# Latent attention: one row maximum over two score banks, two banks for the second scores

### Which function is being tuned?

```python
def _L0_attn_b_ref(x, Wq_d, bq_d, W_qk, b_qk, Wkv_d, bkv_d, Wv_u, bv_u, Wo, bo):
    C_q = x @ Wq_d + bq_d                       # 12 wide
    C_kv = x @ Wkv_d + bkv_d                    # 4 wide, shared by all heads
    q = (C_q @ W_qk + b_qk).reshape(b, s, NUM_HEADS, KV_LAT)
    scores = jnp.einsum('bqhd,bkd->bhqk', q, C_kv) / jnp.sqrt(jnp.asarray(KV_LAT, x.dtype))
    attn = jax.nn.softmax(scores, axis=-1)
    V = (C_kv @ Wv_u + bv_u).reshape(b, s, NUM_HEADS, HEAD_DIM)
    out = jnp.einsum('bhqk,bkhd->bqhd', attn, V).reshape(b, s, NUM_HEADS * HEAD_DIM)
    return out @ Wo + bo

x = x + _L0_attn_a_ref(_layernorm(x), ...)      # causal, 32 heads of 16
x = x + _L0_ffn_ref(_layernorm(x), ...)
x = x + _L0_attn_b_ref(_layernorm(x), ...)      # latent, above
x = x + _L0_ffn_ref(_layernorm(x), ...)
x = x + _L1_attn_a_ref(_layernorm(x), ...)      # state-space scan
x = x + _L1_ffn_ref(_layernorm(x), ...)
x = x + _L1_attn_b_ref(_layernorm(x), ...)      # causal, grouped keys
x = x + _L1_ffn_ref(_layernorm(x), ...)
```

### What does the change do?

For the latent attention alone, a row maximum now reads two adjacent banks (two tiles) in one instruction; first scores go in pairs of tiles into banks 0 and 1 or 2 and 3, and a pair is issued ahead of every second second-score tile. Second scores have banks 4 and 5 in turn, where they had three; values take bank 6; turned maxima and turned outputs share bank 7, with waits between them. The lead of 28 tiles is now 6 + 8 pairs, and the places of the turnings, the copy and the normalization are counted in pairs; the output is turned at the third group of four tiles instead of the second. The causal attentions have the values that they had.

```diff
+        self.pair = 1 if causal else 2
+        self.seconds = (2, 3) if causal else (4, 2)
+        self.value_bank, self.max_bank, self.out_bank = (5, 6, 7) if causal else (6, 7, 7)
+
+    def first_bank(self, u, j=0):
+        return self.pair * (u % 2) + j
+
+    def second_bank(self, i):
+        return self.seconds[0] + i % self.seconds[1]
...
-LEAD = {True: 8, False: 12}
-TURN_AT, COPY_AT, NORM_AT = 2, 3, 8
+LEAD = {True: 8, False: 6}
+TURN_AT = {True: 2, False: 1}
+COPY_AT = {True: 3, False: 2}
+NORM_AT = {True: 8, False: 6}
+OUT_AT = {True: 1, False: 2}
...
 def attend_tensor(pe, m, a, stacks_ready, values_ready):
     firsts, seconds = max_tiles(a), key_tiles(a)
-    n1, n2 = len(firsts), len(seconds)
+    n1, n2 = len(firsts) // a.pair, len(seconds)
+    turned = {"maxima": 0, "outputs": 0}
...
         if u >= 2:
             pe.wait_ge(a.maxed, u - 1)
...
+        for j, tile in enumerate(firsts[a.pair * x:a.pair * x + a.pair]):
+            bank = m.bank[:, a.first_bank(u, j), :]
...
     def turn_maxima(hg):
...
+        if a.max_bank == a.out_bank and turned["outputs"]:
+            pe.wait_ge(a.normed, turned["outputs"])
...
     def shifted_scores(i):
...
-        if i >= 3:
-            pe.wait_ge(a.exped, i - 2)
+        if i >= a.seconds[1]:
+            pe.wait_ge(a.exped, i - a.seconds[1] + 1)
...
     def turn_output(hg):
...
+        if a.max_bank == a.out_bank:
+            pe.wait_ge(a.m_copied, turned["maxima"])
...
-        ahead(i + lead)
+        if i % a.pair == 0:
+            ahead(i // a.pair + lead)
         shifted_scores(i)
         kt = seconds[x].block
         if x + 1 == keys_upto(a, kt):
             n = NT * hg + kt
             if n >= 1:
                 values(n - 1)
-            if n >= 5 and kt == 1:
+            if hg >= 1 and kt == OUT_AT[a.causal]:
                 turn_output(hg - 1)
...
 def attend_vector(dve, m, a):
     firsts = max_tiles(a)
-    n1 = len(firsts)
+    n1 = len(firsts) // a.pair
...
+        bank = a.first_bank(u)
+        if a.pair == 2:
+            scores = m.bank[:, bank:bank + 2, :]
+        else:
+            scores = m.bank[:, bank, tile.all()].rearrange("p (g n) -> p g n", g=tile.heads)
         dve.wait_ge(a.scored, u + 1)
-        dve.tensor_reduce(m.mx[:, hg % 2, v:v + tile.heads],
-                          m.bank[:, u % 2, tile.all()].rearrange("p (g n) -> p g n", g=tile.heads), AX.X,
-                          ALU.max).then_inc(a.maxed, 1)
+        dve.tensor_reduce(m.mx[:, hg % 2, v:v + a.pair * tile.heads], scores, AX.X, ALU.max).then_inc(a.maxed, 1)
```

More of the change, by code:

```diff
@@ L563, in attend_tensor @@
     firsts, seconds = max_tiles(a), key_tiles(a)
-    n1, n2 = len(firsts), len(seconds)
+    n1, n2 = len(firsts) // a.pair, len(seconds)
+    turned = {"maxima": 0, "outputs": 0}
     def scores(u):
         hg, x = divmod(u, n1)
-        tile = firsts[x]
         if x == 0:
@@ L573, in scores @@
             pe.wait_ge(a.maxed, u - 1)
[L574 to L581, removed]
+        for j, tile in enumerate(firsts[a.pair * x:a.pair * x + a.pair]):
+            bank = m.bank[:, a.first_bank(u, j), :]
+            for g in range(tile.g, tile.g + tile.heads):
+                at = tile.columns(g)
+                qt = tile.block
+                mm = pe.matmul(bank[:, at], a.q(GRP * hg + g)[0:a.rows[0]][:, qt * P:(qt + 1) * P],
+                               a.k(GRP * hg + g)[0:a.rows[0]][:, 0:tile.width], start=True, stop=not a.causal)
+                if a.causal:
+                    mm = pe.matmul(bank[:, at.stop - P:at.stop], m.identb[:, :], m.maskS[:, :],
+                                   start=False, stop=True)
         mm.then_inc(a.scored, 1)
@@ L589, in turn_maxima @@
             pe.wait_ge(a.m_copied, hg)
+        if a.max_bank == a.out_bank and turned["outputs"]:
+            pe.wait_ge(a.normed, turned["outputs"])
         for qt in range(NT):
-            mm = pe.transpose(m.bankb[0:2 * GRP, 6, qt * P:(qt + 1) * P], m.mp[:, hg % 2, qt, :],
+            mm = pe.transpose(m.bankb[0:2 * GRP, a.max_bank, qt * P:(qt + 1) * P], m.mp[:, hg % 2, qt, :],
                               m.identb[:, :])
         mm.then_inc(a.m_turned, 1)
+        turned["maxima"] += 1
     def shifted_scores(i):
@@ L601, in shifted_scores @@
             pe.wait_ge(a.m_placed, 32 * (hg + 1))
-        if i >= 3:
-            pe.wait_ge(a.exped, i - 2)
+        if i >= a.seconds[1]:
+            pe.wait_ge(a.exped, i - a.seconds[1] + 1)
         for g in range(tile.g, tile.g + tile.heads):
             at = tile.columns(g)
-            mm = pe.matmul(m.bank[:, 2 + i % 3, at], a.k(GRP * hg + g)[0:a.rows[1]][:, kt * P:(kt + 1) * P],
+            mm = pe.matmul(m.bank[:, a.second_bank(i), at], a.k(GRP * hg + g)[0:a.rows[1]][:, kt * P:(kt + 1) * P],
                            a.q(GRP * hg + g)[0:a.rows[1]][:, lo:S], start=True, stop=not a.causal)
             if a.causal:
-                mm = pe.matmul(m.bank[:, 2 + i % 3, at.start:at.start + P], m.identb[:, :], m.maskT[:, :],
+                mm = pe.matmul(m.bank[:, a.second_bank(i), at.start:at.start + P], m.identb[:, :], m.maskT[:, :],
                                start=False, stop=True)
@@ L622, in values @@
                 if tile.block == kt:
-                    mm = pe.matmul(m.bank[32 * g:32 * g + 32, 5, lo:S], a.v(GRP * hg + g, kt),
+                    mm = pe.matmul(m.bank[32 * g:32 * g + 32, a.value_bank, lo:S], a.v(GRP * hg + g, kt),
                                    a.probs[:, (n2 * hg + x) % SLOTS, tile.columns(g)], start=(kt == 0),
@@ L631, in turn_output @@
             pe.wait_ge(a.normed, hg)
+        if a.max_bank == a.out_bank:
+            pe.wait_ge(a.m_copied, turned["maxima"])
         for qt in range(NT):
-            mm = pe.transpose(m.bank[:, 7, qt * P:(qt + 1) * P], a.ost[:, hg % 2, qt * P:(qt + 1) * P],
+            mm = pe.transpose(m.bank[:, a.out_bank, qt * P:(qt + 1) * P], a.ost[:, hg % 2, qt * P:(qt + 1) * P],
                               m.ident[:, :])
         mm.then_inc(a.o_turned, 1)
+        turned["outputs"] += 1
     def ahead(u):
@@ L639, in ahead @@
             scores(u)
-        if u % n1 == TURN_AT and n1 < u < n1 * (NG + 1):
+        if u % n1 == TURN_AT[a.causal] and n1 < u < n1 * (NG + 1):
             turn_maxima(u // n1 - 1)
@@ L662, in attend_vector @@
     firsts = max_tiles(a)
-    n1 = len(firsts)
+    n1 = len(firsts) // a.pair
     def maximum(u):
         hg, x = divmod(u, n1)
-        tile = firsts[x]
+        tile = firsts[a.pair * x]
         v = GRP * tile.block + tile.g
+        bank = a.first_bank(u)
[3 more added lines that the diff above has]
+            scores = m.bank[:, bank, tile.all()].rearrange("p (g n) -> p g n", g=tile.heads)
         dve.wait_ge(a.scored, u + 1)
-        dve.tensor_reduce(m.mx[:, hg % 2, v:v + tile.heads],
-                          m.bank[:, u % 2, tile.all()].rearrange("p (g n) -> p g n", g=tile.heads), AX.X,
-                          ALU.max).then_inc(a.maxed, 1)
+        dve.tensor_reduce(m.mx[:, hg % 2, v:v + a.pair * tile.heads], scores, AX.X, ALU.max).then_inc(a.maxed, 1)
     def split_maxima(hg):
@@ L686, in copy_maxima @@
             dve.wait_ge(a.m_placed, 32 * (hg - 1))
-        dve.tensor_copy(m.mT[:, hg % 2, :], m.bankb[0:2 * GRP, 6, 0:S]).then_inc(a.m_copied, 1)
+        dve.tensor_copy(m.mT[:, hg % 2, :], m.bankb[0:2 * GRP, a.max_bank, 0:S]).then_inc(a.m_copied, 1)
     def normalize(hg):
-        sums = m.bank[:, 7, :].rearrange("p (t g e) -> p t g e", t=NT, g=GRP)
+        sums = m.bank[:, a.out_bank, :].rearrange("p (t g e) -> p t g e", t=NT, g=GRP)
         recip = m.recip[:, :].rearrange("p (t g) -> p t g", g=GRP)
@@ L705, in ahead @@
             split_maxima(u // n1)
-        if u % n1 == COPY_AT and n1 < u < n1 * (NG + 1):
+        if u % n1 == COPY_AT[a.causal] and n1 < u < n1 * (NG + 1):
             copy_maxima(u // n1 - 1)
@@ L713, in attend_vector @@
         ahead(i + lead)
-        if i % n1 == NORM_AT and i > n1:
+        if i % n1 == NORM_AT[a.causal] and i > n1:
             normalize(i // n1 - 1)
@@ L726, in copy_output @@
             act.wait_ge(a.o_turned, hg - 1)
-        act.activation(a.ost[:, hg % 2, :], m.bank[:, 5, :], ACT.Copy).then_inc(a.o_copied, 1)
+        act.activation(a.ost[:, hg % 2, :], m.bank[:, a.value_bank, :], ACT.Copy).then_inc(a.o_copied, 1)
     for i in range(n2 * NG):
@@ L734, in attend_scalar @@
             act.wait_ge(a.valued, slot_free(a, i))
-        act.activation(a.probs[:, i % SLOTS, tile.all()], m.bank[:, 2 + i % 3, tile.all()], ACT.Exp,
+        act.activation(a.probs[:, i % SLOTS, tile.all()], m.bank[:, a.second_bank(i), tile.all()], ACT.Exp,
                        scale=a.scale).then_inc(a.exped, 1)
```

### What does the profiler show before the change?

How to read it: one execution, slowest core, us unless ns; L and a number is a source line. 1 busy time by engine, 2 the same in 40 slices (tenths; PEclk the granted TensorE clock), 3 DMA queues, 4 the chain that set the end, 5 groups by cost and what they waited for, 6 DMA issues and landing times.

```text
span 3888.2 us, 40409 instructions
## 1 busy us (share of the span) xinstructions
PE 3271.3 (84%) x14532; PEld 1428.8 (37%) x14576; DVE 2478.2 (64%) x3473; ACT 1499.2 (39%) x2567; POOL 1084.8 (28%) x784
## 2 busy tenths in 40 slices
PE   0997897689978977899789778998997777998999
PEld 0442332244522322345224223452242234544444
DVE  7646549966465489754564897555647974553654
ACT  0343534413435354224362542252625422433523
POOL 5010007850100068501000585001014851101010
PEclk6898998998989989989899899898998998989999
DMA  4220001122200011132000111320001104022020
GB/s 132 78 70 10 1 1 43 44 71 85 70 10 1 1 43 44 60 95 70 10 1 0 44 43 44 111 71 10 1 1 44 43 17 105 13 66 72 9 63 12
DMA packets 140965, 166.19 MB, mean 43 GB/s; under 512 B 50141, under 2 KB 100057, under 8 KB 140633
## 3 DMA queue, kind: packets, MB, share of 16 engines
q1 hardware_dynamic: 140761, 163.48, 13.1%
HBM read 109.82 MB, written 11.27 MB: 31 GB/s over the span
## 4 chain that ended last, share of the span: by engine, by line
PE 57%; DVE 23%; issue 6%; ACT 5%; DMA 4%; SPq 2%; POOL 2%; another core or an unknown queue 1%; DVEq 0%; ACTq 0%; POOLq 0%
DVE banks L1436 7%; PE banks L577 7%; PE banks L623 7%; DVE row_max L670 5%; PE banks L606 5%; PE banks L1277 4%; PE banks L1079 4%; PE banks L1215 4%; PE banks L920 3%; PE banks L774 3%; DMA arena<-in_wo 3%; DVE arena L1445 2%; PE banks L409 2%; PE banks L1069 2%; DVE arena L1436 2%
## 5 line engine op out<-in xcount | busy, mean ns | idle before, releaser
L670 DVE TENSOR_REDUCE row_max<-banks 128x1 f32<-128x512 f32 (+3 forms) x1216 | 761.0, 657 | 244.4 <-PE banks L580 151.0
L735 ACT ACTIVATE arena<-banks 128x512 f32<-128x512 f32 (+1 forms) x1216 | 658.9, 578 | 587.3 <-PE banks L609 356.3
L1277 PE MATMUL banks<-arena,ident 128*128 128x512 f32 x1024 | 542.6, 669 | 189.6 <-POOL arena L1362 114.7
L388 POOL TENSOR_SCALAR ln_rstd<-ln_mean_var 128x1 f32<-128x1 f32 x112 | 42.4, 379 | 2110.8 <-DVE ln_mean_var L344 2110.8
L577 PE MATMUL banks<-arena 128*128 128x512 bf16 (+4 forms) x1500 | 519.9, 371 | 114.3 <-DVE arena L976 39.8
L1376 POOL TENSOR_TENSOR arena<-arena 128x1024 f32<-128x1024 f32 x172 | 404.0, 2360 | 372.2 <-DMA arena<-state_rows 281.7
L1347 ACT ACTIVATE banks<-arena,A 128x511 f32<-128x511 f32 x512 | 331.7, 681 | 441.6 <-DVE banks L1436 298.0
L606 PE MATMUL banks<-arena 128*128 128x512 bf16 (+4 forms) x1528 | 466.4, 335 | 20.6 <-ACT arena L735 12.3
L1277 PEld LDWEIGHTS banks<-arena,ident 128*128 128x128 f32 x1024 | 206.3, 211 | 516.6 <-issue 209.4
L577 PEld LDWEIGHTS banks<-arena 96*128 96x128 bf16 (+1 forms) x1536 | 156.0, 102 | 503.6 <-DVE row_max L670 358.6
L623 PE MATMUL banks<-arena 128*32 128x512 f32 (+3 forms) x3072 | 327.3, 498 | 1.3
(11 more groups left out here) (187 smaller groups left out, 4434.6 us busy)
## 6 DMA issues: line engine op xcount, KB each, us to landing
arena<-arena SPq DMA_DIRECT2D x312, 128.0 KB
arena<-state_rows SPq DMA_DIRECT2D x64, 512.0 KB, 5.1
arena<-in_W_inT SPq DMA_DIRECT2D x8, 2048.0 KB, 11.7
arena<-in_W_outT SPq DMA_DIRECT2D x4, 2048.0 KB, 11.6
arena<-in_x SPq DMA_DIRECT2D x4, 1024.0 KB, 5.8
arena<-in_wq SPq DMA_DIRECT2D x4, 1024.0 KB, 5.6
arena<-in_wk SPq DMA_DIRECT2D x4, 1024.0 KB, 7.9
arena<-in_wv SPq DMA_DIRECT2D x4, 1024.0 KB, 10.0
```

The lines of the kernel that those rows point to most:

```text
L670: dve.tensor_reduce(m.mx[:, hg % 2, v:v + tile.heads], m.bank[:, u % 2, tile.all()].rearrange("p (g n) -> p g n", g=tile.heads), AX.X, ALU ...
L735: act.activation(a.probs[:, i % SLOTS, tile.all()], m.bank[:, 2 + i % 3, tile.all()], ACT.Exp, scale=a.scale).then_inc(a.exped, 1)
L1277: mm = pe.matmul(m.bank[:, 6, :], m.ident[:, :], m.prod(u)[:, x, :], start=False, stop=(k == 3 and x == 1))
```

### What were the times without the change?

| | |
|---|---|
| median of three runs | 3899.44 us |
| the profiled execution, time | 3889.94 us |
| its span | 3888.2 us |
| TensorE busy | 3271.3 us (84%) |
| VectorE busy | 2478.2 us (64%) |
| ScalarE busy | 1499.2 us (39%) |
| row maxima (all attentions), L670 | 1216 recorded, 761.0 us, 657 ns mean |
| exponentials, L735 | 1216 recorded, 658.9 us, 578 ns mean |
| granted TensorE clock, mean | 0.921 of full |

### What was predicted before the run?

No engine was full: VectorE and TensorE wait on each other in the latent attentions. Opening and steady savings less the closing's cost gave 1.0 to 3.5 us each, 4 to 14 in all, likeliest 10: 3889 us, range 3874 to 3904.

### Faster or slower?

Change in run time: -0.49%.

The kernel takes 3876.68 us (median of four runs, 3875.64 to 3882.34) beside 3897.28 us before (four runs, 3893.03 to 3900.65): 20.6 us less, ratio 0.9951, 95% interval 0.9933 to 0.9968. The profiled execution took 3876.29 us, its span is 3874.6 us.

The account below looks back on a forecast made before the run.

Parts of the forecast that it names:

- pairing gives VectorE's chain slack: Latent attention, score tiles: pairing was to give slack to VectorE's chain, which works 2.48 us on four tiles and waits 0.82.
- Opening: First 28 tiles, only scores and maxima: 0.69 to 0.60 us a tile, 2.5 us less a latent attention.
- Steady stretch: Head groups go from 14.38 to 13.65 us, four tiles staying at 3.31; 4.4 us less a latent attention, or 1.9.
- the border's waits: Head-group border in the steady stretch: 1.00 us of waiting, to be hidden except about 0.4 for the output's turning.
- The doubt: Steady stretch: exponentials 0.49 us apart save 0.7 us a head group, 0.59 apart only 0.3.
- the better case: Steady stretch with exponentials 0.49 us apart: 0.7 us less a head group, 4.4 us over six and a quarter.
- Closing: Seven groups of four tiles without first scores: 2.40 us becomes 2.89 for lack of the third bank, 3.4 us more.
- The way to a slower kernel: Exponentials 0.59 us apart and no opening gain, so the closing outweighs: 6 us more, 3905 us; slower had chance 0.15.

### Why was the prediction right in its direction, and what it mis-sized?

First scores are the products that VectorE reduces to row maxima, second scores those that ScalarE takes the exponential of. The opening of a latent attention ends at its first second score, the steady stretch at its last row maximum, and the closing at its last normalization. Tiles go in groups of four with their value products, and a head group has four such groups.

**The main cause.** The kernel became faster because first scores have four banks in place of two, so that TensorE can issue them while VectorE is behind. With unpaired tiles and nothing else altered, going from four first-score banks to two took the kernel from 3861.8 to 3899.7 us (from 0.9924 to 1.0021 of the kernel before on the same chips), the opening from 17.0 to 20.5 us and a steady head group from 13.25 to 14.13. From the first first-score to the addition, one latent attention was 133.4 us before; giving up the third second-score bank made it 136.5, the later places of the turnings and the normalization (with the shared bank) 135.3, the two further first-score banks 125.4, issuing and signalling in pairs 130.1, and one maximum over two banks 129.2. Each of these adds one thing to the one before it; other orders were not tried, so how far one step's worth depends on another is not shown.

**It was the pairing, said the prediction; it was the banks.** The forecast held that pairing gives VectorE's chain slack. The slack came, but this step named the wrong cause: it lies in the two further banks that the pairs brought with them, and the pairing by itself costs. Two single maxima in place of the one over two banks left the head group at 13.74 us, beside 13.75 with the one; and with the four banks but no pairing at all the kernel took 3861.8 us, where the changed kernel takes 3876.7. Two first scores in a row put the first second score of four tiles 0.44 us behind the value products and not 0.23, and the exponentials' chain starts later by that; four tiles take 3.31 us paired and 3.10 unpaired. Without pairing, TensorE waited for row maxima for 57.7 us over the opening and the steady stretch of one attention with two banks, and for 28.9 with four. The Trainium skill, Perfetto Trace Analysis, section "Matmuls", has independent matmul groups rotate through different banks, so that the reading of one overlaps the next group's matmuls; the trace agrees, as the halved waits show.

**Opening.** Forecast 2.5 us less, with VectorE's pace going from 0.69 to 0.60 us a tile; measured 20.73 to between 17.3 and 17.7 us, 3.1 to 3.4 less. The pace became 0.58 a tile, VectorE's stop of 0.37 us for the turning of the maxima went, and the first second score waits for 26 maxima where it waited for 27; against that, the first maximum starts 0.43 us later, as it needs two tiles. The mechanism is as forecast, and the saving was set too low.

**Steady stretch.** Forecast: plain groups of four tiles stay at 3.31 us, with the exponentials' two banks as the chain, and the border's waits go, 13.65 us a head group where it was 14.38. Measured: 3.31 and 13.75; the group with the output's turning takes 0.49 us more than a plain one, where about 0.4 was forecast. The chain is the one forecast: second scores wait for exponentials for 19.2 us of one attention's opening and steady stretch, where it was 1.2. The doubt was whether exponentials follow each other 0.49 or 0.59 us apart. The first two of four, which set the chain, came 0.49 apart by the second scores that they release (389.86 - 389.37), so the better case held: 88.4 to 84.2 us in the second attention, and 3.6 to 4.7 less in each of the four, where the forecast had 1.9 to 4.4.

**Closing.** Forecast 3.4 us more a latent attention, seven groups of four tiles at 0.49 each; measured 3.05 more (21.66 to 24.71). The seven groups grew by 0.49 us each as forecast (a plain one from 2.39 to 2.88), which makes 3.4; what the term left out are the ends of the stretch, by the trace 0.1 us shorter ahead of the first group and 0.3 shorter behind the last. The mechanism is as told, the last second score waits for the second exponential: with two banks for second scores alone in the kernel before, only this stretch grew, to 24.80 us, and the kernel took 3907.7 us beside 3893.0.

**The sum.** Forecast 4 to 14 us less, likeliest 10, so 3889 us within 3874 to 3904; measured 3876.7, inside the range but near its lower end, and 20.6 us less by the medians, 17.9 by the four latent attentions in the traces. That is about twice the likeliest gain, since all three terms were off to the same side: the opening gave 0.6 to 0.9 us an attention more than forecast, the steady stretch 0.5 to 1.6 more than the middle of its range, since the likeliest case was put halfway between a good and a bad one and the good one came, and the closing cost 0.4 less. The way to a slower kernel, exponentials 0.59 us apart and nothing from the opening, did not come.

### What carries over to other kernels?

Where an in-order engine puts long work (here 1.0 us of value products) between short items that another engine frees, count the banks of the short items first: two more banks were worth 38 us here (without pairing), one instruction over two of them about 4 by the traces. Take a bank from a stage that waits only in a short stretch, and say what that stretch then costs: in the kernel before, the third second-score bank did nothing for the steady stretch, and giving it up cost 3.1 us an attention in the closing. Then look at what paces the work next: with four first-score banks the second scores' two are what the steady stretch waits for. Before merging items into pairs, look at what the pair pushes back in the issuing engine's order: the four banks without pairs made the fastest kernel, 3861.8 us. One maximum over two banks without the paired order was not tried.

### What did the hardware show that was not expected?

In the opening of the second of the four latent attentions, TensorE's granted clock was 0.50 of full before, which is the lower of its two levels, 1.2 GHz, and 0.79 on the mean after, though TensorE was busy for 11.37 of 17.68 us after and for 17.01 of 20.73 before. The clock is not what made the opening shorter: in the third latent attention of the changed kernel it stood at 0.50 throughout the first sixteen tiles,

```profile
1898.00:1907.00 9.00, 7.62 (x15) 0.92 (x14) 8.98 (x8) 0.00 (x0) 0.00 (x0) 0.50 0.00 0
```

and their maxima took

```profile
1897.57 9.42 DVE L696 TENSOR_REDUCE row_max<-banks 128x2 f32<-128x1024 f32 x8 [1.19 <-PE banks L591]
```

9.42 us, beside 9.23 with the clock mostly at 1.00 in the first attention, and 11.04 for the same sixteen tiles in the kernel before, with two banks and the clock at 0.50. Why the clock rose in the changed kernel's openings is not shown.

A maximum over 1024 elements in two banks starts the next one 1.13 us later, two over 512 take 2 x 0.60 = 1.19: one instruction less is worth 0.06 us and not the 2 x 0.69 - 1.23 = 0.15 that the times of single instructions would suggest. Putting the one instruction in place of two took a latent attention from 130.05 to 129.19 us. The Trainium skill, Advanced Engine Details and Errata, section "The Read-Write Bubble", lists large tiles and one instruction over several PSUM banks as workarounds, since on ScalarE and VectorE a memory latency shows between instructions; the runs agree in the sign.
